# Two of five gathers in every tenth slot replaced by column copies on VectorE and ScalarE

## What was changed

In slots 14, 24, 34, ... 624, GpSimd leaves out the gathers of edges 3 and 4 of each partition. Instead VectorE (edge 4) and ScalarE (edge 3) copy the 128 source columns out of `table[0:64]`, one instruction per node, with the node number loaded from an SBUF row into a register: 16 copies after the usual work in each of eight slots, ahead of the slot that uses them. TensorE turns the copied columns into the sum by one matmul each with a 64x64 identity. The factor 1 + eps moves from `table` into `W3T`. The node numbers are loaded by four DMAs at the end of the first gather stage's SyncE program, 31 x 128 elements of 4 bytes each.

```diff
+        EVERY = 2 * S
+        COPIED_SLOT = EVERY + 4
+        BY_DVE, BY_ACT = 4, 3
+        STEP = 16
+        copied_src = sb(ctx, "copied_src", [4, 31, P], int32)
+        COPIED = [g for g in range(COPIED_SLOT, G, EVERY)]
...
+                    for j, row in ((BY_DVE, 0), (BY_ACT, 1)):
+                        for T in range(2):
+                            of = src.rearrange("(g p j) -> j g p", p=P, j=TG)[j, COPIED[T]::2 * EVERY, :]
+                            sp.dma_start(copied_src[2 * row + T:2 * row + T + 1, :, :], of.unsqueeze(0),
+                                         allow_slow_non_contiguous=True).then_inc(src_copied, 16)
...
+            rows_dve = sb(here, "rows_by_dve", [D, 2, P])
+            rows_act = sb(here, "rows_by_act", [D, 2, P])
...
+            def copy_rows(engine, regs, row, k, s, copy, to, copied):
+                T = s // EVERY
+                engine.wait_ge(src_copied, 64)
+                step = s % EVERY
+                engine.load(regs, copied_src[2 * row + T:2 * row + T + 1, ds(at(k, 1, 0), 1), step * STEP:(step + 1) * STEP]
+                            .rearrange("o a n -> o (a n)"))
+                for n in range(STEP):
+                    node = engine.snap(regs[n], min_val=0, max_val=NODES - 1)
+                    last = copy(to[:, T % 2, step * STEP + n:step * STEP + n + 1], table[0:D, ds(node, 1)])
+                if step == P // STEP - 1:
+                    last.then_inc(copied, 1)
...
                         for j in range(TG):
+                            if g in COPIED and j in (BY_DVE, BY_ACT):
+                                continue
...
+                        T = copied_count(k, s)
+                        pe.wait_ge(dve_copied, T)
+                        nc.tensor.matmul(PS[:, s % SUMS, BY_DVE * D:(BY_DVE + 1) * D], rows_dve[:, s // EVERY % 2 ^ 1, :],
+                                         ident[0:D, 0:D], start=False, stop=False)
+                        pe.wait_ge(act_copied, T)
+                        nc.tensor.matmul(PS[:, s % SUMS, BY_ACT * D:(BY_ACT + 1) * D], rows_act[:, s // EVERY % 2 ^ 1, :],
+                                         ident[0:D, 0:D], start=False, stop=False)
+                        pe.wait_ge(gathered[r], at(k, 2 * 48, 48 * (s // RING) + 16 * TG))
+                        nc.tensor.matmul(PS[:, s % SUMS, 0:BY_ACT * D], ident[:, :], X_r[:, 0:BY_ACT * D],
                                          start=False, stop=True).then_inc(sum_put, 1)
...
+                            if slots == BODY and s % EVERY < P // STEP:
+                                copy_rows(act, act_rows, 1, k, s, by_act, rows_act, act_copied)
+                    def by_act(to, of):
+                        return act.activation(to, of, ACT.Copy)
...
+                            if slots == BODY and s % EVERY < P // STEP:
+                                copy_rows(dve, dve_rows, 0, k, s, by_dve, rows_dve, dve_copied)
+                    def by_dve(to, of):
+                        return nc.vector.tensor_copy(to, of)
...
-                        nc.vector.tensor_scalar(x1_rows(c, 1), x1_put(c, 1), eps1c[D:P, :], None,
-                                                ALU.mult).then_inc(x1T_odd, 1)
+                        nc.vector.tensor_copy(x1_rows(c, 1), x1_put(c, 1)).then_inc(x1T_odd, 1)
+                    nc.vector.tensor_scalar(W3T[0:D, :], W3T[0:D, :], eps1c[0:D, :], None, ALU.mult)
```

More of the change, by code:

```diff
@@ L174, in gnn_kernel @@
         idx_flat = idx_ring[:, :, :].rearrange("p s j -> p (s j)")
+        EVERY = 2 * S
[3 more added lines that the diff above has]
+        copied_src = sb(ctx, "copied_src", [4, 31, P], int32)
+        src_copied = ctx.enter_context(nc.semaphore("src_copied"))
+        COPIED = [g for g in range(COPIED_SLOT, G, EVERY)]
+        dve_rows = [nc.vector.alloc_register(f"dve_row{n}") for n in range(STEP)]
+        act_rows = [nc.scalar.alloc_register(f"act_row{n}") for n in range(STEP)]
         window_regs = [nc.vector.alloc_register(f"window_reg{s}") for s in range(S)]
@@ L1133, in gnn_kernel @@
             hot = sb(here, "hot_c", [P, RING, TG, WIN])
+            rows_dve = sb(here, "rows_by_dve", [D, 2, P])
+            rows_act = sb(here, "rows_by_act", [D, 2, P])
+            dve_copied = sem("dve_copied")
+            act_copied = sem("act_copied")
             e_loaded = [sem(f"c_e_loaded{r}") for r in range(RING)]
@@ L1143, in gnn_kernel, with by_engine, copied_count @@
             x1T_odd = sem("x1T_odd")
+            def by_engine(k, s):
+                return s % EVERY == COPIED_SLOT % EVERY and not (isinstance(k, int) and k * BODY + s < COPIED_SLOT)
+            def copied_count(k, s):
+                return at(k, 2, (s - COPIED_SLOT % EVERY) // EVERY)
+            def copy_rows(engine, regs, row, k, s, copy, to, copied):
[9 more added lines that the diff above has]
+                    last.then_inc(copied, 1)
             def x1_put(c, odd):
@@ L1185, in edge_sum @@
                                          start=True, stop=False)
-                        pe.wait_ge(gathered[r], at(k, 32 * TG, 16 * TG * (s // RING) + 16 * TG))
-                        nc.tensor.matmul(PS[:, s % SUMS, 0:HC], ident[:, :], X[:, r, :, :].rearrange("p t c -> p (t c)"),
+                        X_r = X[:, r, :, :].rearrange("p t c -> p (t c)")
+                        if not by_engine(k, s):
+                            each = 32 if r == COPIED_SLOT % RING else 0
+                            pe.wait_ge(gathered[r], at(k, 32 * TG - 2 * each, (16 * TG - each) * (s // RING) + 16 * TG))
+                            nc.tensor.matmul(PS[:, s % SUMS, 0:HC], ident[:, :], X_r, start=False,
+                                             stop=True).then_inc(sum_put, 1)
+                            return
+                        T = copied_count(k, s)
[7 more added lines that the diff above has]
+                        nc.tensor.matmul(PS[:, s % SUMS, 0:BY_ACT * D], ident[:, :], X_r[:, 0:BY_ACT * D],
                                          start=False, stop=True).then_inc(sum_put, 1)
@@ L1227, in body @@
                                            ACT.Relu).then_inc(msg_ready, 1)
+                            if slots == BODY and s % EVERY < P // STEP:
+                                copy_rows(act, act_rows, 1, k, s, by_act, rows_act, act_copied)
+                    def by_act(to, of):
+                        return act.activation(to, of, ACT.Copy)
                     for c in range(CHUNKS):
                         act.wait_ge(x1_turned, c + 1)
-                        act.activation(x1_rows(c, 0), x1_put(c, 0), ACT.Identity,
-                                       scale=eps1c[0:D, :]).then_inc(x1T_even, 1)
+                        act.activation(x1_rows(c, 0), x1_put(c, 0), ACT.Copy).then_inc(x1T_even, 1)
+                    act.wait_ge(x1T_odd, CHUNKS)
+                    act.wait_ge(x1T_even, CHUNKS)
                     all_bodies(act, body)
@@ L1257, in body @@
                             add(k, s, firsts[s % S])
+                            if slots == BODY and s % EVERY < P // STEP:
+                                copy_rows(dve, dve_rows, 0, k, s, by_dve, rows_dve, dve_copied)
+                    def by_dve(to, of):
+                        return nc.vector.tensor_copy(to, of)
                     for c in range(CHUNKS):
                         dve.wait_ge(x1_turned, c + 1)
-                        nc.vector.tensor_scalar(x1_rows(c, 1), x1_put(c, 1), eps1c[D:P, :], None,
-                                                ALU.mult).then_inc(x1T_odd, 1)
+                        nc.vector.tensor_copy(x1_rows(c, 1), x1_put(c, 1)).then_inc(x1T_odd, 1)
+                    nc.vector.tensor_scalar(W3T[0:D, :], W3T[0:D, :], eps1c[0:D, :], None, ALU.mult)
                     for s in range(AHEAD):
                         one_hot(0, s)
+                    dve.wait_ge(x1T_even, CHUNKS)
+                    dve.wait_ge(x1T_odd, CHUNKS)
                     all_bodies(dve, body)
```

## What the kernel has to compute

```python
x = _layernorm(x + _L0_gnn_ref(...), axis=-1)          # the first layer; its result is x1
msg = jax.nn.relu(x[src] + edge_attr)                  # 400,000 x 64
agg = jax.ops.segment_sum(msg, dst, num_segments=12500)
h = (1.0 + eps) * x + agg
out = jax.nn.relu(h @ W.T + b)
return _layernorm(x + out, axis=-1)
```

## The kernel as it stood

| | |
|---|---|
| measured, median of 3 | 8708.5 us (8708.28 to 8709.69) |
| profiled execution, span | 9891.9 us |
| first gather stage in it | about 20 to 4,560 us |
| second gather stage in it | from about 5,300 to 9,830 us |
| GpSimd busy | 5971.1 us (60%) |
| TensorE matmul busy | 4453.7 us (45%) |
| VectorE busy | 1871.7 us (19%) |
| ScalarE busy | 1227.4 us (12%) |
| DMA share in the second gather stage | 0.20 |

### Profiler output for the unedited kernel

How to read it: one execution, slowest core, us unless ns; L and a number is a source line. 1 busy time by engine, 2 the same in 40 slices (tenths; PEclk the granted TensorE clock), 3 DMA queues, 4 the chain that set the end, 5 groups by cost and what they waited for, 6 DMA issues and landing times. The chain is left out here.

```text
span 9891.9 us, 83720 instructions
## 1 busy us (share of the span) xinstructions
PE 4453.7 (45%) x22708; PEld 2814.4 (28%) x22708; DVE 1871.7 (19%) x4867; ACT 1227.4 (12%) x2032; POOL 5971.1 (60%) x6274
## 2 busy tenths in 40 slices
PE   3443343434334434336984444444444444444445
PEld 1222222222222222224972222222222222222223
DVE  2111111111111111115873000000000000000002
ACT  0000000000000000003773000000000000000001
POOL 6666666666666666662004666666666666666663
PEclk6666666666666666667986666666666656666656
DMA  3222222222222222224761112212211122121211
GB/s 79 70 68 68 66 70 68 68 68 68 68 66 69 68 68 68 67 68 115 198 167 39 45 45 48 46 44 47 46 45 45 45 46 47 45 46 45 47 45 40
DMA packets 797537, 635.32 MB, mean 64 GB/s; under 512 B 532396, under 2 KB 615523, under 8 KB 796813
## 3 DMA queue, kind: packets, MB, share of 16 engines
q1 hardware_dynamic: 550578, 323.30, 12.4%
q0 software_dynamic: 200416, 208.55, 11.0%
q10 hardware_dynamic: 46450, 102.55, 3.2%
HBM read 524.99 MB, written 108.90 MB: 64 GB/s over the span
## 5 line engine op out<-in xcount | busy, mean ns | idle before, releaser
L372 POOL DMA_INDIRECT Z<-in_x_dram,src_idx x3125 | 2970.4, 951 | 1578.7 <-issue 879.8
L1173 POOL DMA_INDIRECT X<-x_scratch,src_idx x3125 | 2963.4, 948 | 1539.3 <-issue 904.3
L417 PE MATMUL PS<-ZT,W_sb 128*64 128x320 f32 x2500 | 1164.9, 606 | 2729.9 <-ACT ZT L457 2467.5
L1195 PE MATMUL PS<-hot_c,msg_c 128*64 128x48 f32 x6250 | 827.4, 253 | 1947.7 <-issue 1943.9
L1195 PEld LDWEIGHTS PS<-hot_c,msg_c 128*64 128x64 f32 x6250 | 650.1, 168 | 2369.5 <-issue 2264.4
L417 PEld LDWEIGHTS PS<-ZT,W_sb 128*64 128x64 f32 x2500 | 386.8, 180 | 3155.6 <-issue 2004.2
L523 DVE BATCH_NORM_STATS2 stats<-PS 128x320 f32 (+1 forms) x624 | 279.4, 490 | 3645.7 <-remote 3205.2
L457 ACT ACTIVATE ZT<-PS 128x640 f32<-128x640 f32 x625 | 428.8, 702 | 4120.7 <-remote 3458.6
L1247 DVE TENSOR_TENSOR table<-table,PS 64x48 f32 x625 | 130.2, 208 | 3938.7 <-DMA shares_scratch<-counts 2790.7
L1184 PE MATMUL PS<-E,ident 128*128 128x320 f32 x1250 | 687.1, 622 | 278.1 <-issue 277.0
L1226 ACT ACTIVATE msg_c<-PS 128x320 f32<-128x320 f32 x625 | 259.1, 437 | 4189.3 <-DMA counts_scratch<-table 2464.6
(11 more groups left out here) (133 smaller groups left out, 2470.8 us busy)
## 6 DMA issues: line engine op xcount, KB each, us to landing
Z<-in_edge_attr_dram SPq DMA_DIRECT2D x625, 160.0 KB
E<-in_edge_attr_dram SPq DMA_DIRECT2D x625, 160.0 KB
h_scratch<-h_ring ACTq DMA_DIRECT2D x312, 320.0 KB
hT<-h_scratch SPq DMA_DIRECT2D x312, 320.0 KB
Z<-in_x_dram,src_idx POOLq DMA_INDIRECT x3125
X<-x_scratch,src_idx POOLq DMA_INDIRECT x3125
x_nodes<-in_x_dram SPq DMA_DIRECT2D x1, 3125.0 KB
x_ring<-in_x_dram SPq DMA_DIRECT2D x25, 125.0 KB
```

Source lines behind the costliest of these rows:

```text
L372: nc.gpsimd.indirect_dma_start(out=Z[:, r, j, 0:D], out_offset=None, in_=x, in_offset=bass.IndirectOffsetOnAxis(ap=src_idx[:, n:n + 1], ax ...
L417: nc.tensor.matmul(PS[ab * D:(ab + 1) * D, bank + c, 0:HC], W1_sb[:, :], ZT[:, s % 2, c * HC:(c + 1) * HC], start=True, stop=True)
L1173: nc.gpsimd.indirect_dma_start(out=X[:, r, j, :], out_offset=None, in_=x1_dram, in_offset=bass.IndirectOffsetOnAxis(ap=src_idx[:, n:n + 1] ...
L1195: last = nc.tensor.matmul(PS[D:P, SUMS + s % SUMS, 0:WIN], msg[:, s % RING, j, :], hot[:, s % RING, j, :], start=(j == 0), stop=(j == TG - 1))
```

## On the chip

Run time went down by 1.4%.

The change took 8585.35 us (median of 4 runs, 8583.33 to 8587.6) against 8709.1 us for the kernel before in the same comparison (8708.28 to 8714.22): 124 us less, a ratio of 0.9857 with a 95% interval of 0.9843 to 0.9871, clear of 1.

The account below looks back on a forecast made before the run. GpSimd's issue of indirect gathers, one per 1.25 us, was taken to bound the second gather stage. From 8,708 us, 155 for dropped gathers came off and 25 for index loads went on: about 8,580 us, range 8,545 to 8,950.

Parts of the forecast that it names:

- GpSimd's issue of gathers: Second gather stage: indirect gathers are the path at 1.25 us each; dropping 124 gives back 155 us at most.
- The index loads: End of the first gather stage: four strided loads of 15,872 4-byte elements may delay the next stage by 10 to 30 us.
- both engines have room: Second gather stage, 60 us per ten slots: VectorE's work takes 48 to 56 us, ScalarE's 52 to 60; both fit, ScalarE barely.
- loads of 16 registers: VectorE and ScalarE, second gather stage: 2 to 3 us each, eight per ten slots, 16 to 24 us on each engine.
- copies at 0.2 and 0.25 us: Second gather stage, 128 single-column copies per engine per ten slots: 26 us on VectorE at 0.2, 32 on ScalarE at 0.25.
- The 0.37 for "slower": Whole kernel: chance 0.37 that the change is slower, against 0.58 faster and 0.05 the same.
- a rival in which a copy costs 0.45 us: Second gather stage: copies on ScalarE or VectorE need 83 us per ten slots against 62.5, near 9,980 us; no separate chance.

## Afterwards

### Why the prediction was right

**The main cause is GpSimd's issue of gathers, and it was named.** The prediction took one gather as 1.25 us of the path and 124 dropped ones as 155 us. With the gathers dropped and nothing in their place the kernel took 8557.25 us against 8712.21, 155 us less; the gathers still started 1.25 us apart. The change keeps 124 us of that: 8709.1 to 8585.35 us, where 8,580 was predicted.

**The index loads lay in their range, below the value in the sum.** They were put at 10 to 30 us, and 25 went into the sum. Moving the four loads of single elements to a stretch in which SyncE and the DMA engines are idle brought the kernel from 8585.35 to 8567.82 us. In the trace the stretch behind them was 14.6 us shorter, because ScalarE's first activation waited 4.1 us for its data and not 17.9: its load stood in the same queue behind the packets of 4 bytes. Against the kernel before, that stretch was 11.9 us longer in the change.

**That both engines have room was right; the work was put 1.5 to 2.4 times too high.** The prediction gave VectorE 48 to 56 us and ScalarE 52 to 60 of 60 us per ten slots, with loads of 16 registers at 2 to 3 us and copies at 0.2 and 0.25 us. Measured were 1.17 and 0.80 us of idle time at a load and copies of 0.126 and 0.111 us, so eight groups take (1.17 + 2.01) x 8 = 25.4 and (0.80 + 1.78) x 8 = 20.6 us, and with one-hots, adds and ReLUs VectorE has 32 and ScalarE 25 us of work in 60. Two terms were mis-sized. The 1.06 us that stood idle at a load of five registers were scaled up with the number of registers to 2 to 3 us, while 16 left 1.17; the load itself does grow, from 0.59 to 1.10 us, but about half of the 1.06 was not the load. And the recorded duration of a one-column operation, 158 and 294 ns, was taken nearly whole or with something added (0.2 and 0.25 us), while neighbours overlap. The 0.37 for "slower" rested on these sizes and on a rival in which a copy costs 0.45 us. Making every copy twice shows how far off that was: 8561.6 us, no slower than with each copy made once (8567.82).

**One term was missing.** With the index loads out of the way, the kernel with copies is still 10.6 us slower than the one without (8567.82 against 8557.25). GpSimd did not wait for the copied rows; gathers became longer. In the change 87 gathers took over 1.0 us, up to 1.19 instead of 0.945, and 84 of these start 0.05 to 0.20 us after VectorE begins a one-hot. The kernel before has 27 such. Summed, the gathers beside a one-hot's start are lengthened by 16.8 us in the change and by 5.2 in the kernel before; the second stage lost 12.4 us beyond what its dropped gathers explain. The copies themselves lengthen nothing: with twice as many the count fell to 36 and the loss to 1 us. Without VectorE's copies the count is 27, and the 2.7 us lost there are spread over all gathers. The copies only move the one-hots in time, to where gathers start more often.

That a one-hot makes a gather longer rests on this: over seven traces, those of the kernels without copies among them, all 377 gathers that start 0.05 to 0.20 us after one are over 1.0 us, and of 20,226 others only 15; the lengthening falls steadily with the offset; and when the gather starts first, or up to 0.04 us after the one-hot, the one-hot is longer (up to 0.48 us in place of 0.41) and not the gather. It was not tried to move the one-hots alone.

The Trainium skill, in "SBUF — State Buffer", section "Who interferes with whom", says that a VectorE instruction with two SBUF inputs contends with a GpSimd instruction that reads SBUF. The one-hot has two such inputs and the gather takes its indices from SBUF, so this trace agrees, with up to 0.24 us a time. That section also says of an earlier probe that `tensor_tensor` was not seen to stall DMA; the gathers here are indirect DMAs, and the one-hot, which is such an instruction, does lengthen them. The same section says that a copy in a two-port mode blocks GpSimd for its whole length. No run here shows that of the 64x1 copies: the 611 gathers of the change that started among them took 0.94 to 0.96 us.

So the account closes on the spans of the two traces: 155.2 us for the gathers, less 11.9 for the index loads, 12.4 for the longer gathers and 1.0 behind the last gather, leaves the 129.9 us by which the spans differ. (The medians differ by 124; the traced run of the kernel before, at 8713.27 us, is 4 us above the median beside the change.)

**The nearness of the sum is in part luck.** It took off 25 us for the index loads alone. They cost 11.9 us in the trace, and the 12.4 us of longer gathers, which the prediction put at nothing, fill up the rest.

### What to carry to other kernels

If one engine issues without gaps and the time from one issue to the next, times their count, makes most of the measured time, work taken off it comes back one for one, as it did here, and doing it on engines that wait anyway is nearly free: size their room by a whole group's time in sequence, not by adding recorded durations. Put the helper's own small loads where their queue is idle; here moving four DMAs of 4-byte elements won 17.5 us by the medians and 14.6 in the trace. Where one engine's instructions hold up the start of the engine on the path, what counts is how often the two starts fall together, and any change of the other's rhythm can move that, as the copies did here for some 11 us. And compare a profile's span with the measured time before reading waits from it: the first trace of the kernel before had about 1,170 us more idle time before GpSimd's gathers than a second one of the same kernel.

### What the runs showed of the hardware

- A load of 16 registers from SBUF takes 1.10 us on VectorE and 1.02 on ScalarE, one of five registers 0.59 on VectorE. The engines stand idle for 1.17 us (VectorE) and 0.80 (ScalarE) at the load of 16.
- Sixteen 64x1 copies whose source column is in a register take 2.01 us on VectorE and 1.78 on ScalarE. Two copies with the same register take 0.16 us together on VectorE (6500.94, 6501.10, 6501.26 in the run with each copy made twice).
- Four DMAs of 15,872 single elements of 4 bytes hold SyncE's issue for 73 to 83 us. Their packets take 97 to 106 us, and a large load issued behind them in the same queue lands 12 to 15 us late.
- An indirect gather of 128 rows takes 0.945 us, and one starts every 1.25 us. It takes up to 1.18 us when it starts 0.05 to 0.28 us after a one-hot with both inputs in SBUF, the less the later it starts. When it starts from 0.02 us before to 0.04 us after the one-hot, it takes 0.94 us and the one-hot up to 0.48 in place of 0.41.
